# A state-space block on one core: the opening of the kernel rearranged (idle TensorE filled, softplus in two parts, dt*u of the first chunk turned earlier)

**Profiler page.** The page is one execution under the profiler, slowest core; times in us unless marked ns, Lnnn a source line. Parts: engine busy times, 40 slices in busy tenths (PEclk is TensorE's granted clock), DMA queues, the critical chain, the costliest instruction groups (busy, mean ns, idle before and its releaser), DMA issues.

```text
span 457.2 us, 8951 instructions
## 1 busy us (share of the span) xinstructions
PE 429.9 (94%) x3624; PEld 312.3 (68%) x3624; DVE 372.1 (81%) x399; ACT 287.2 (63%) x406; POOL 324.4 (71%) x155
## 2 busy tenths in 40 slices
PE   8898998899998999999999799999999999999996
PEld 5334776676675776677678676677667887786872
DVE  2568998889789899978569789997758899898881
ACT  4449685696784655866855465594866678566410
POOL 2013985698787867687688667686788899799770
PEclk9899999899999999999999799999999999999999
DMA  8409600002456300001099300001048700000201
GB/s 279 168 13 362 228 2 0 1 1 8 141 160 208 94 1 1 24 4 5 29 249 235 111 0 2 2 24 6 1 141 253 223 8 1 24 1 1 70 0 47
DMA packets 29112, 35.79 MB, mean 78 GB/s; under 512 B 15184, under 2 KB 17872, under 8 KB 29072
## 3 DMA queue, kind: packets, MB, share of 16 engines
q1 hardware_dynamic: 29072, 35.23, 25.5%
HBM read 30.80 MB, written 4.42 MB: 77 GB/s over the span
## 4 chain that ended last, share of the span: by engine, by line
PE 46%; DVE 18%; POOL 9%; issue 8%; ACT 5%; POOLq 1%; DVEq 0%; ACTq 0%
PE dbu_ps L654 15%; PE y_ps L667 13%; DVE h L886 13%; POOL prod L514 9%; DVE u L849 4%; PE work_ps L577 3%; PE work_ps L611 3%; PE work_ps L582 3%; PE work_ps L592 2%; PE dbu_ps L611 2%; DVE x_sb L839 1%; ACT sz L711 1%; PE work_ps L604 1%; PE y_ps L632 1%; PE work_ps L573 1%
## 5 line engine op out<-in xcount | busy, mean ns | idle before, releaser
L514 POOL TENSOR_TENSOR prod<-h,c_rep 128x1024 f32<-128x1024 f32 x127 | 298.7, 2370 | 81.8 <-DVE h L886 67.2
L886 DVE TENSOR_TENSOR_SCAN h<-d_a,dbu_ps 128x512 f32<-128x512 f32 x256 | 293.2, 1201 | 27.5 <-PE dbu_ps L654 25.5
L792 ACT ACTIVATE d_a<-dt,a_neg 128x512 f32<-128x512 f32 x256 | 177.2, 718 | 91.7 <-DVE h L886 91.2
L654 PEld LDWEIGHTS dbu_ps<-diag,dtu_rows 64*128 64x128 f32 x2048 | 127.5, 188 | 60.9 <-issue 37.7
L654 PE MATMUL dbu_ps<-diag,dtu_rows 64*128 64x128 f32 x2048 | 151.7, 286 | 14.5 <-DVE h L886 13.0
L667 PE MATMUL y_ps<-ident,prod 128*128 128x128 f32 x1024 | 139.6, 280 | 1.0 <-POOL prod L514 1.0
L667 PEld LDWEIGHTS y_ps<-ident,prod 128*128 128x128 f32 x1024 | 113.0, 142 | 27.9 <-issue 14.3
L577 PE MATMUL work_ps<-w_z,xn 128*128 128x512 f32 x60 | 30.3, 605 | 0.0
L849 DVE SCALAR_TENSOR_TENSOR u<-work_ps,vec,u 128x511 f32<-128x511 f32 (+2 forms) x36 | 26.4, 735 | 3.5 <-ACT u L742 3.1
L573 PE MATMUL work_ps<-xn,w_x 128*128 128x512 f32 x48 | 26.3, 631 | 0.0
L520 POOL TENSOR_TENSOR rstd<-var_eps,minus_half 128x4 f32<-128x4 f32 x4 | 4.6, 1146 | 29.7 <-DVE var_eps L835 29.6
(11 more groups left out here) (90 smaller groups left out, 259.0 us busy)
## 6 DMA issues: line engine op xcount, KB each, us to landing
c_rep<-c_dram SPq DMA_DIRECT2D x32, 512.0 KB, 5.2
diag<-diag_dram SPq DMA_DIRECT2D x48, 128.0 KB, 4.3
x_sb<-in_x_rows SPq DMA_DIRECT2D x4, 512.0 KB, 3.5
xt_sb<-in_x_cols SPq DMA_DIRECT2D x4, 512.0 KB, 3.6
diag_dram<-diag SPq DMA_DIRECT2D x16, 128.0 KB, 7.0
out_cols<-xt_sb SPq DMA_DIRECT2D x8, 256.0 KB, 2.1
diag<-in_ada_w SPq DMA_DIRECT2D x3, 512.0 KB, 6.4
w_x<-in_in_x_w SPq DMA_DIRECT2D x1, 512.0 KB, 6.9
```

The costliest lines, as they stand in the source:

```text
L514: nc.gpsimd.tensor_tensor(prod[:, g % RP].rearrange("p n t -> p (n t)"), h[:, g % RH].rearrange("p n t -> p (n t)"), c_rep[:, j, :], ALU.m ...
L654: op = nc.tensor.matmul(bank[:, k * P:(k + 1) * P], lhsT=rows[lane, k, :], rhs=diag[lane, (b * SETS + j) % RS, k].rearrange("p t n -> p (t ...
L792: nc.scalar.activation(d_a[:, i % RA, :], dt[:, q % RT, :], ACT.Exp, scale=a_neg[:, a_col:a_col + 1]).then_inc(da_ready, 1)
L886: nc.vector.tensor_tensor_scan(h[:, g % RH, n, :], d_a[:, i % RA, :], dbu, 0.0, ALU.mult, ALU.add).then_inc(scan_done, 1)
```

**Timings so far.**

| what | value |
|---|---|
| time, median of 3 | 457.97 us |
| profiled execution: its own time, span | 458.94 us, 457.2 us |
| TensorE busy | 429.9 us (94%) |
| VectorE busy | 372.1 us (81%) |
| ScalarE busy | 287.2 us (63%) |
| GpSimd busy | 324.4 us (71%) |
| mean granted TensorE clock | 0.985 of full speed |
| ScalarE table load, mean of one | 1.28 us |
| SiLU in place over four chunks (128x2048) | 1.91 us |

**Reference program.**

```python
ada = silu(c) @ ada_w.T + ada_b; shift, scale, gate = split(ada, 3)
xn = layernorm(x, ln_g, ln_b) * (1 + scale) + shift
x_in, z = split(xn @ in_proj_w.T, 2)
u = silu(causal_conv4(x_in) + conv_b)
dt_r, B, C = split(u @ x_proj_w.T, [64, 80])
dt = softplus(dt_r @ dt_proj_w.T + dt_proj_b); A = -exp(A_log)
# for every step t, channel d, state n
h = h * exp(dt_t * A) + (dt_t * u_t) * B_t
y_t = sum_n h * C_t
out = x + gate * (((y + u * D_param) * silu(z)) @ out_proj_w.T)
```

**Modification.** After the four small transposes of the first part of `ada`, TensorE makes 13 more transposes of the identity into a PSUM bank that nobody reads until it is overwritten. ScalarE turns only chunk 0 of dt through softplus as it leaves PSUM; chunks 1 to 3 leave as a plain copy with bias, between the first exponentials, and get their softplus in place in one instruction at unit 3.5, with a table load on each side. GpSimd's dt*u products of chunks 1 to 3 and their transposes move to later positions, as do the `skip` scalings of chunks 1 to 3. TensorE turns dt*u of chunk 0 ahead of the dt matmuls of chunks 2 and 3. The dt matmuls of chunks 1 to 3 use other PSUM banks, and the first `dbu` products no longer wait for all four dt evictions.

```diff
--- before.py
+++ after.py
@@ -51,6 +51,7 @@
     RU, RT, RW = 2 * C, 2 * C, 6
     SUM_LAG = 4.3
     WARM_UP = 34
+    KEEP_WARM = 13
 
     ctx = ExitStack()
     with ctx:
@@ -219,19 +220,22 @@
             put(-86, "sp", "xp", 0, 0)
             put(-86, "act", "softplus_table")
             for c in range(C):
-                put_stage(-84.9 + 0.1 * c, "dt", c, 0)
-                put(-84.9 + 0.1 * c, "act", "dt", c, 0)
+                put_stage((-84.9, -84.5, -83.95, -83.9)[c], "dt", c, 0)
+                put((-84.9, -68.5, -67.5, -66.5)[c], "act", "dt", c, 0)
             put_stage(-84.85, "bct", 0, 0)
             put(-85, "dve", "bct", 0, 0)
             put(-84, "act", "exp_table")
+            put(3.5, "act", "softplus_table")
+            put(3.6, "act", "softplus", 0, 0)
+            put(3.7, "act", "exp_table")
             put(-84, "dve", "dtu", 0, 0)
             put_stage(-84, "du", 0, 0)
             put(-83.8, "dve", "du", 0, 0)
             for s in range(SETS):
                 put((-83.9, -83.7)[s] if s < 2 else STATES * (s - 2) - 0.3, "dve", "diag", s, 0)
             for c in range(1, C):
-                put(0.5 + 2 * c, "pool", "dtu", c, 0)
-                put_shared(4 + 2.5 * c, "du", c, 0, 1.2)
+                put(5.5 + 2 * c, "pool", "dtu", c, 0)
+                put_shared(7.3 + 2 * c, "du", c, 0, 1.2)
             for k in range(1, KT):
                 put_shared(2 * k - 0.9, "z", k, 0, 1.5, pace=0.3)
 
@@ -301,7 +305,7 @@
         for b in range(BATCHES):
             for c in range(C):
                 q = b * C + c
-                put(q * PASS - 8 if q > 0 else -4, "act", "skip", c, b)
+                put(q * PASS - (8 if b > 0 else 3) if q > 0 else -4, "act", "skip", c, b)
                 put(q * PASS + 2, "pe", "y_start", b, c)
                 for j in range(J):
                     g = group_no(b, c, j)
@@ -353,13 +357,13 @@
         spare = [dbu_ps[i][:, s * T:(s + 1) * T] for i in range(SET_BUFS) for s in range(STATES)]
         own = {("xt", 0): work_ps[0][:], ("xt", 1): work_ps[1][:], ("in", 0): y_ps[0][:], ("in", 1): y_ps[1][:],
                ("in", 2): spare[0], ("in", 3): spare[1], ("z", 0): spare[3], ("xp", 0): work_ps[0][:],
-               ("bct", 0): work_ps[1][:], ("dt", 0): y_ps[1][:], ("dt", 1): spare[0], ("dt", 2): spare[1],
-               ("dt", 3): spare[2], ("du", 0): spare[3]}
+               ("bct", 0): work_ps[1][:], ("dt", 0): y_ps[1][:], ("dt", 1): y_ps[0][:], ("dt", 2): work_ps[0][:],
+               ("dt", 3): work_ps[1][:], ("du", 0): spare[3]}
         before = {("in", 0): ("ada", 0), ("xp", 0): ("xt", 0), ("bct", 0): ("xt", 1),
-                  ("dt", 0): ("in", 1), ("dt", 1): ("in", 2), ("dt", 2): ("in", 3), ("du", 0): ("z", 0)}
+                  ("dt", 0): ("in", 1), ("dt", 1): ("in", 0), ("dt", 2): ("xp", 0), ("dt", 3): ("bct", 0), ("du", 0): ("z", 0)}
         bank_of = {}
         previous = {}
-        holder = [("xp", 0, 0), ("bct", 0, 0)]
+        holder = [("dt", 2, 0), ("dt", 3, 0)]
         for what in work_of("pe"):
             if what[0] not in made or what[3] > 0:
                 continue
@@ -405,10 +409,10 @@
 
         def multiply_dt_u(eng, on, c, b):
             q = b * C + c
-            if b == 0:
-                on.wait_ge(taken["dt"], c + 1)
+            if q == 0:
+                on.wait_ge(taken["dt"], 1)
             else:
-                on.wait_ge(dt_ready, b)
+                on.wait_ge(dt_ready, b + 1)
             on.wait_ge(u_ready, q + 1)
             if q >= 2:
                 on.wait_ge(made["du"], q - 1)
@@ -548,6 +552,9 @@
                     op = nc.tensor.transpose(turned_bank[part][:, m * BATCHES:(m + 1) * BATCHES],
                                              ada_rows[:, m * P:(m + 1) * P], ident[0:BATCHES, 0:BATCHES])
                 op.then_inc(ada_turned, 1)
+                if part == 0:
+                    for _ in range(KEEP_WARM):
+                        nc.tensor.transpose(spare[3][:, 0:P], ident[:], ident[:])
 
             def stage(kind, j, b, step):
                 ps = bank_of[kind, j, b]
@@ -624,9 +631,9 @@
                     b, c = what[1:]
                     q = b * C + c
                     pe.wait_ge(du_scaled, q + 1)
-                    if q == 1:
-                        pe.wait_ge(taken["dt"], 1)
-                    elif q >= 2:
+                    if q < 2:
+                        pe.wait_ge(taken["dt"], 2 - q)
+                    else:
                         pe.wait_ge(gated, q - 1)
                     for k in range(KT):
                         op = nc.tensor.matmul(y_ps[q % 2][:, k * P:(k + 1) * P], lhsT=u_of(c, b)[:, k * P:(k + 1) * P],
@@ -642,8 +649,6 @@
                         pe.wait_ge(diag_loaded[(b * SETS + j) % RS], 16 * LANES * (loads_of((b * SETS + j) % RS, b) + 1))
                     if j == 0:
                         pe.wait_ge(taken["du"], q + 1)
-                    if no == 0:
-                        pe.wait_ge(taken["dt"], C)
                     if no >= SET_BUFS:
                         pe.wait_ge(scan_done, STATES * (no - SET_BUFS + 1))
                     rows = dtu_rows[:, q % RW]
@@ -713,7 +718,7 @@
                 if kind == "softplus":
                     act.wait_ge(taken["dt"], C * (b + 1))
                     slot = b * C % RT
-                    all_c = dt[:, slot:slot + C, :]
+                    all_c = dt[:, slot + (b == 0):slot + C, :]
                     nc.scalar.activation(all_c, all_c, ACT.Softplus).then_inc(dt_ready, 1)
                     return
                 if kind == "skip":
@@ -782,10 +787,10 @@
                     q = b * C + c
                     if i == 0:
                         act.wait_ge(a_ready, 1)
-                    if j == 0 and n == 0 and b == 0:
-                        act.wait_ge(taken["dt"], c + 1)
-                    elif j == 0 and n == 0 and c == 0:
-                        act.wait_ge(dt_ready, b)
+                    if i == 0:
+                        act.wait_ge(taken["dt"], 1)
+                    elif j == 0 and n == 0:
+                        act.wait_ge(dt_ready, b + 1)
                     if i >= RA:
                         act.wait_ge(scan_done, i - RA + 1)
                     a_col = c * N + 2 * j + n
```

**After the run.** About level: a run takes 0.45% less time than it did.

The change makes the kernel 0.45% faster: 454.94 us (median of 20 executions, 454.35 to 457.42) against 457.64 us (20 executions of the kernel before beside them, 455.93 to 459.64), ratio 0.9955 with a 95% interval of 0.9938 to 0.9972. The medians lie 2.70 us apart, the means 2.06 us (455.55 against 457.61 us). The profiled execution took 456.83 us, with a span of 455.0 us.

A forecast was written before the change was run, and what follows sets the result against it. The prediction read two stretches of the opening by what ends last in each, and took GpSimd as nearly full after 50 us. 1.8 + 0.85 = 2.65 us off 458.0 gave about 455.3 us, range 452.0 to 458.8 us.

The forecast's parts named there:

- I carry all 1.8 us: Input projections: with TensorE's clock kept up, the second pair of chunks starts about 1.8 us earlier, all carried to the total.
- the first scan 0.85 us sooner: Start of the scan: decays stand about 3 us sooner, the dt*u branch ends last, the scan starts about 0.85 us sooner.
- only change place, so an earlier start is kept, not enlarged: After 50 us, GpSimd busy 9.85 of 10 us: moving its three dt*u products adds nothing to the earlier start.
- the scans do not starve behind ScalarE's 4.1 us block: Unit 3.5: six decay buffers cover five scans at some 2 us each, so 4.1 us more on ScalarE should not starve scans.

**Why the total came out as forecast by luck, and one of its two terms did not.**

The forecast was 455.3 us, a gain of 2.65 us, and 454.94 us was measured, 2.70 us less. It was made of 1.8 us for the clock kept up in the input projections and 0.85 us for an earlier first scan. Only the second is what the runs show; the total came out right by luck.

**The main cause.** With every stretch at full clock the opening and the first 64 scans of the changed code are about 1.6 us shorter: 130.49 us from the start of the normalised input xn to scan 64 in the trace of the change without its transposes, against 132.09 us in that of the kernel before with the transposes alone. Both ran all of it at full clock. Two moves make it, and behind scan 64 the stretches at full clock are equal. GpSimd's dt*u products of chunks 1 to 3 placed later bring 0.85 us; the early turn of chunk 0's dt*u together with the split softplus brings 0.89 us at the first scan and costs 0.14 us after it. The lowest times agree: 454.35 us against 455.93 us, 1.58 us. The means of 20 executions each lie 2.06 us apart, the medians 2.70 us. Of what the 1.6 us leave of the 2.06 us, about 0.2 us may be time outside the span of the instructions, which was 1.80 us on average in the change and 2.00 us in 45 other executions of the kernel before; the rest was not traced; the spread of the lower clock is the likely cause. That the medians lie still further apart is where each falls between the clusters of its executions: the change's lies 0.59 us above its own lowest time, the kernel before's 1.71 us.

**Step that failed: "I carry all 1.8 us" for the transposes.** The price of the dip was right: from xn to the copy of the x projection it is 17.49 us with the half clock and 15.79 us without, 1.70 us. That every execution would save it was not. With the 13 transposes alone the kernel took 457.64 us against 457.18 us, ratio 1.0009 (0.9985 to 1.0033), so at most 0.7 us is in them. Without them but with all the rest, executions average 455.67 us, 1.47 us under the kernel before beside them, and their lowest time is 454.18 us, where the change has 454.35 us. Three profiled kernels had the pause of 1.79 us and no transposes: the half clock followed in the kernel before; in the change without transposes and in the kernel with the later products alone the clock stayed at 1.00. The step took one profile's dip for every execution's. The Trainium skill, page "TensorE: Matmul & The Clock Gate", section "What's actually happening", says that how many matmuls run at the lower clock after the start of a kernel varies from run to run. These traces agree, and show the same of stretches in the middle of a kernel: some executions have one at a given place and others do not.

**Step that held: the first scan 0.85 us sooner.** At full clock the stretch from the x projection's copy to the first scan shrank from 7.90 to 7.01 us, 0.89 us, and the products ended last, as reasoned. (The prediction's own figures, 36.73 less 0.6 plus 1.1 us, give 37.23 us, 0.95 us before 38.18 us and not 0.85 us.) The turn of dt*u itself began 1.46 us sooner after that copy, but the dt matmuls of chunks 2 and 3 then ran between it and the first products. The two halves need each other: with the split and the later products but the late turn the stretch was 7.71 us; with the early turn but all softpluses up front it was 8.92 us, since the later dt matmuls and the table load then delay the decays, and the kernel took 457.74 us. In the change's profiled execution the same stretch took 9.73 us, because TensorE was at the lower clock there (mean 0.66 between 30 and 40 us); read alone, that profile would have the first scan made worse.

**Step that failed: GpSimd's products "only change place, so an earlier start is kept, not enlarged".** GpSimd's busy time does not change (324.4 and 324.1 us), but what VectorE waits for does. VectorE was busy 10.00 of 10 us between 50 and 60 us before, and part of that was waiting: its diagonal product `diag`, the identity times rows with B, took 1.84 us when it was issued into a running product of GpSimd and 0.67 us otherwise. Before scan 8 this happened twice. With the products later it does not, and scan 8 follows scan 0 after 12.59 us instead of 14.96 us. By scan 64 it has given back 1.52 us of the 2.37 us, where the same products are now done. The Trainium skill, page "SBUF — State Buffer", section "Who interferes with whom", says that a VectorE instruction with two SBUF inputs contends with a GpSimd instruction that reads SBUF, and that issue order decides who blocks. The trace agrees in both directions: behind VectorE's diagonal product GpSimd's product took 2.66 us instead of 2.36 us.

**Step that held: the scans do not starve behind ScalarE's 4.1 us block.** Two table loads and the softplus of chunks 1 to 3 cost 0.14 us between scans 8 and 20, against the change with all softpluses up front. The chain of waits of the change does run through it, on TensorE's side: from 44.08 to 51.69 us it passes the block, the eviction of a z product and the transposes that need its bank.

```profile
44.08 0.72 ACT d_a L797
44.82 1.28 ACT L689
46.12 1.49 ACT dt L722
47.62 1.28 ACT L692
48.92 0.72 ACT d_a L797
49.64 0.48 ACT sz L752
50.16 0.66 PE work_ps L573 x4
50.82 0.87 PE y_ps L672 x8
```

So a block of 4.1 us can stand on the chain and, against a kernel without it, cost 0.14 us.

**What the sum missed.** The sum of 2.65 us was right by two errors of opposite sign: a term of 1.8 us that no run shows in the measured time (0.7 us at most), and in its place 0.85 us from GpSimd's order and some 1.1 us from how the two medians fall among executions with more or less of the lower clock, neither of them forecast. In the means the gain is 2.06 us. Why some versions have more of the lower clock is not settled. With the later products alone the code was 0.85 us shorter, yet its executions averaged 457.45 us against 457.14 us, at a mean clock of 0.9888 against 0.9921. The change with dt*u of chunk 0 turned late is the same case (0.88 us shorter from xn to scan 64, 457.89 us against 457.54 us). No experiment isolated what decides it; the traces show where it happens, behind TensorE's longest pauses (last part).

**What to carry to other kernels.**

Read a difference of half a per cent from segments between fixed points of the timeline that have the same granted clock, and never price a clock dip from one profile as if every execution had it: look at the mean clock of many executions first. An engine at 100% busy may be waiting inside its instructions; compare the duration of the same instruction at different places, and where two engines hold each other up, the order of their work is worth as much as its amount. A change that frees one of two branches that end together needs its partner: here each half alone gave at most 0.19 us, or lost 1.0 us, and both together 0.89 us.

**What the runs showed that was not expected.**

- The same code took many times: in ten executions of the kernel with the transposes alone the mean granted clock was between 0.981 and 0.996 and the time between 455.85 and 459.48 us. A stretch of 3.4 us at the lower clock (0.83 over 10 us) cost 1.70 us in the input projections, 0.94 and 1.10 us between scans 20 and 28 (two kernels), and 1.6 us between scans 64 and 128.
- The stretches at the lower clock appear in a few places only: at 15, 33, 83, about 150 and about 255 us. All but the one at 33 us, 12 of the 13 in the eight traces, begin 1.0 to 1.7 us behind the end of one of TensorE's longest pauses (1.79 to 3.01 us, at about 12, 78, 145 and 251 us), or within it. Every version has the last three of these pauses, and no trace has a stretch behind each of them; with all softpluses up front a pause of 2.79 us at 39 us had none. So such a pause came before nearly every stretch, but did not bring one on by itself. Removing the pause at 12 us was no gain that the times show; in the profile of the transposes alone the stretch at 15 us is absent and one at 150 us is there.
- TensorE was at the lower clock for 6.8 us around the first scan in the change's profile, though it had been busy 9.00 of the 10 us before 30 us and its only pause there was 0.87 us. In their one profile each, the same code without the transposes had full clock there, and so did the code with eight more transposes in that pause.
